# A new opening for an adaLN block with linear attention and a table-coded FFN

**Profiler page.** How to read it: one execution, slowest core, us unless ns; L and a number is a source line. 1 busy time by engine, 2 the same in 40 slices (tenths; PEclk the granted TensorE clock), 3 DMA queues, 4 the chain that set the end, 5 groups by cost and what they waited for, 6 DMA issues and landing times.

```text
span 1291.1 us, 14367 instructions
## 1 busy us (share of the span) xinstructions
PE 1188.0 (92%) x5528; PEld 569.4 (44%) x5528; DVE 745.4 (58%) x1106; ACT 392.3 (30%) x608; POOL 356.6 (28%) x344
## 2 busy tenths in 40 slices
PE   4499699889999798796999999999999999999998
PEld 4255345444554343342444444444444444444443
DVE  2449789998856467976788698987621110010010
ACT  0224355645663532313233242433223210000000
POOL 1101000000030533525355263644523221111111
PEclk9889899999999899898999999999999999999999
DMA  9413111121201342121032131212121244444441
GB/s 326 130 33 110 66 65 35 64 98 66 74 25 65 119 165 99 57 90 66 29 107 80 66 106 72 77 69 106 39 106 48 77 179 153 153 153 153 153 153 65
DMA packets 52229, 125.79 MB, mean 97 GB/s; under 512 B 5216, under 2 KB 15456, under 8 KB 47040
## 3 DMA queue, kind: packets, MB, share of 16 engines
q1 hardware_dynamic: 52160, 124.87, 27.7%
HBM read 77.15 MB, written 47.71 MB: 97 GB/s over the span
## 4 chain that ended last, share of the span: by engine, by line
PE 64%; DVE 16%; issue 11%; ACT 4%; POOL 4%; DMA 1%; POOLq 0%; SPq 0%; DVEq 0%; ACTq 0%
PE bank L1128 20%; PE bank L1129 20%; PE bank L1130 20%; DVE look_buf L893 3%; DVE w_ffn L893 2%; DVE look_buf L890 1%; DVE arena L890 1%; PE bank L1247 1%; PE bank L1136 1%; DVE qp L921 1%; DVE shared L912 1%; ACT h L592 1%; ACT h_f L593 1%; DMA xg<-in_x 1%; PE bank L1281 1%
## 5 line engine op out<-in xcount | busy, mean ns | idle before, releaser
L1128 PE MATMUL bank<-h,w_ffn 128*128 128x512 f16 (+1 forms) x528 | 203.3, 385 | 23.8 <-DVEq L906 12.5
L1129 PE MATMUL bank<-h,w_ffn 128*128 128x512 f16 (+1 forms) x528 | 202.8, 384 | 0.0
L1130 PE MATMUL bank<-h,w_ffn 128*128 128x512 f16 (+1 forms) x528 | 202.4, 383 | 0.0
L544 POOL TENSOR_TENSOR shared<-hid_f,shared 128x512 f16<-128x512 f32 (+1 forms) x88 | 112.7, 1281 | 311.8 <-ACT shared L716 311.8
L1062 DVE SCALAR_TENSOR_TENSOR hid_f<-bank,sc,shared 128x512 f32<-128x512 f32 (+1 forms) x88 | 65.8, 748 | 151.2 <-PE bank L1130 114.1
L1069 DVE SCALAR_TENSOR_TENSOR shared<-bank,sc,gb_row 128x512 f32<-128x512 f32 x32 | 24.0, 751 | 215.6 <-PE bank L1130 215.6
L1128 PE MATMUL bank<-w_ffn 128*128 128x512 f16 (+1 forms) x352 | 136.3, 387 | 0.9 <-DVE hid_f L1062 0.9
L716 ACT ACTIVATE shared<-hid_f 128x512 f16<-128x512 f32 (+1 forms) x88 | 55.4, 630 | 267.1 <-DVE hid_f L1062 267.1
L1129 PE MATMUL bank<-w_ffn 128*128 128x512 f16 (+1 forms) x352 | 136.2, 387 | 0.0
L1130 PE MATMUL bank<-w_ffn 128*128 128x512 f16 (+1 forms) x352 | 136.2, 387 | 0.0
L1128 PE MATMUL bank<-arena,h 128*128 128x512 f16 x256 | 101.4, 396 | 7.9 <-issue 6.5
(11 more groups left out here) (183 smaller groups left out, 2029.5 us busy)
## 6 DMA issues: line engine op xcount, KB each, us to landing
hid_dram<-shared SPq DMA_DIRECT2D x80, 256.0 KB, 2.0
w_ffn<-hid_dram SPq DMA_DIRECT2D x8, 2560.0 KB, 9.6
xg<-in_x SPq DMA_DIRECT2D x16, 1024.0 KB, 7.2
qp_dram<-qp SPq DMA_DIRECT2D x8, 1024.0 KB, 4.9
x_dram<-xg SPq DMA_DIRECT2D x8, 1024.0 KB, 4.1
xg<-x_dram SPq DMA_DIRECT2D x8, 1024.0 KB, 4.8
out<-xg SPq DMA_DIRECT2D x7, 1024.0 KB, 11.4
qp<-qp_dram SPq DMA_DIRECT2D x6, 1024.0 KB, 5.2
```

Of the source, the lines that this page charges most:

```text
L544: pool.tensor_tensor(hid[0:m, e % HIDS, 1], hid_f[0:m, e % 2], hid[0:m, e % HIDS, 0], ALU.subtract).then_inc(hid_done, 1)
L1128: pe.matmul(dst, a_hi, b_hi, start=first, stop=False)
L1129: pe.matmul(dst, a_hi, b_lo, start=False, stop=False)
L1130: last = pe.matmul(dst, a_lo, b_hi, start=False, stop=end)
```

**Starting point.**

| What | Value |
|---|---|
| time, median of 3 | 1290.37 us |
| profiled execution: its own time, its span | 1292.91 us, 1291.1 us |
| PE busy over the span | 1188.0 us (92%) |
| DVE busy, POOL busy | 745.4 us (58%), 356.6 us (28%) |
| PE busy, 0 to 40 us (four stretches of 10) | 2.53, 10.00, 1.25, 3.63 us |
| DMA traffic, 10 to 20 us | 390 GB/s |
| 100 to 140 us: PE busy, DVE busy | 34.78 us, 39.41 us |
| 140 to 180 us: PE busy, DVE busy | 34.08 us, 27.98 us |
| 580 to 620 us: PE busy, DVE busy | 27.54 us, 26.24 us |
| idle of PE at the gate products, released by DVE (580 to 620 us) | 12.5 us, once |
| chain of waits: a piece at 421.22 us, put down to "issue" | 6.98 us |

**Task.**

```python
mod = (silu(c) @ wmod).reshape(2, 6, 1, 512)     # x: (2, 2048, 512) float32
sa, ca, ga, sb, cb, gb = mod[:, 0..5]            # ga, gb: at least 0.25 in size, sign kept
h = layernorm(x) * (1 + ca) + sa
q, k, v = h @ q_w.T + q_b, ...                   # 16 heads of 32
qp, kp = elu(q) + 1, elu(k) + 1
attn = (qp @ (kp.T @ v)) / (qp @ kp.sum() + 1e-6)
x = x + ga * (attn @ o_w.T + o_b)
h = layernorm(x) * (1 + cb) + sb
x = x + gb * ((silu(h @ lut[gate_idx].T) * (h @ lut[up_idx].T)) @ lut[down_idx].T)
```

**Modification.** GpSimd's `all_max` goes. In its place TensorE multiplies the per-partition maxima, broadcast, by the identity, so every partition gets all 128 values in PSUM, and VectorE takes their maximum (`amax`). Scale and shift become two row products with `silu(c)` repeated over 32 columns, are turned back by transposes, and the gates one tiled product of four 32-row parts, spread by `head_out` in stage 1 and not in stage 0. Loads are put in another order: x and the k weights first, the gates' parts and the later rows last. The first projection waits for h chunk by chunk. The maxima of the two attention matrices move as well (`m_largest`), the second three slots earlier on VectorE. The cut diff:

```diff
-            load_mod(1)
-            load_mod(0)
-            sp.dma_start(xg[:, 0], xv[0]).then_inc(x_in[0], 16)
-            sp.dma_start(raw[0], chunked(kwT)).then_inc(raw_in[0], 16)
-            load_mod(2)
-            sp.dma_start(raw[1], chunked(vwT)).then_inc(raw_in[1], 16)
-            for row, src in ((kb_row[:], kb), (vb_row[:], vb), (obga[:, 0], ob), (obga[:, 1], ob)):
-                sp.dma_start(row, src.partition_broadcast(P)).then_inc(rows_in, 16)
-            sp.dma_start(qb_col, qb).then_inc(rows_in, 16)
-            sp.dma_start(raw[2], chunked(qwT)).then_inc(raw_in[2], 16)
-            load_mod(5)
-            sp.dma_start(xg[:, 1], xv[1]).then_inc(x_in[1], 16)
-            load_mod(4)
-            load_mod(3)
...
+            sp.dma_start(xg[:, 0], xv[0]).then_inc(x_in[0], 16)
+            sp.dma_start(raw[0], chunked(kwT)).then_inc(raw_in[0], 16)
+            load_mod(1)
+            load_mod(0)
+            sp.dma_start(raw[1], chunked(vwT)).then_inc(raw_in[1], 16)
+            sp.dma_start(raw[2], chunked(qwT)).then_inc(raw_in[2], 16)
+            load_row(kb_row[:], kb).then_inc(rows_in, 16)
+            sp.dma_start(qb_col, qb).then_inc(rows_in, 16)
+            load_two(0)
+            sp.dma_start(xg[:, 1], xv[1]).then_inc(x_in[1], 16)
+            load_mod(4)
+            load_mod(3)
+            load_two(1)
+            load_mod(2)
+            load_mod(5)
+            load_two(2)
+            load_row(vb_row[:], vb).then_inc(late_in, 16)
+            for b in range(BATCHES):
+                load_row(obga[:, b], ob).then_inc(late_in, 16)
+            sp.wait_ge(mrows_done, 1)
+            for j in range(6, FC - 1):
                 load_gate_up(j, idx_in[3])
...
+                    sp.wait_ge(g_done, 1)
+                    sp.wait_ge(consts, 3)
+                    load_gate_up(FC - 1, idx_in[3])
...
-            def all_max(n, count):
-                pool.wait_ge(maxed, count)
-                pool.partition_all_reduce(c1(C_AMAX + n), c1(C_MAX + n), P, RMAX).then_inc(reduced, 1)
-                pool.wait_ge(reduced, count)
...
+            norm(0, stats_done, ve_done, rstd_done, nmr_done)
+            link(pool.memset(head_out[:], 0.0))
...
-            all_max(S_LUT, 1)
-            norm(0, stats_done, ve_done, rstd_done, nmr_done)
-            all_max(S_K, 2)
-            all_max(S_H1, 3)
-            all_max(S_V, 4)
             for c in range(KC):
                 h_lo_a(0, 0, c)
-            pool.wait_ge(h_done, 8)
-            all_max(S_Q, 5)
-            def h2_max():
-                pool.wait_ge(xn_done, 4 * 1 + 4)
...
-                pool.wait_ge(cols_done, 2)
+                pool.wait_ge(g_done, 1)
...
-                                 7: [lambda: qn_lo(0, 2), lambda: qn_lo(0, 3), lambda: all_max(S_M0, 7)]}, M_LATE)
+                                 7: [lambda: qn_lo(0, 2), lambda: qn_lo(0, 3)]}, M_LATE)
...
+            def g_copy():
+                act.wait_ge(g_done, 1)
+                act.activation(g_row, bank[0][:], ACT.Copy).then_inc(g_read, 1)
...
+            def amax(n, count, src):
+                dve.wait_ge(reduced, count)
+                dve.tensor_reduce(c1(C_AMAX + n), src, AX.X, ALU.max).then_inc(amax_done, 1)
+                dve.wait_ge(amax_done, count)
...
-                dve.wait_ge(reduced, count)
+                amax(n, count, bank[6][:, 0:P])
...
+            def mod_rows(i, n):
+                rows = 2 * HEAD
+                dve.wait_ge(mrows_done, i + 1)
+                dve.tensor_scalar(mod_row[i][0:rows], bank[MROW_BANK[i]][0:rows], head_sum[0:rows, 0:1], None, ALU.add).then_inc(mrow_done, 1)
+                dve.wait_ge(mrow_done, i + 1)
+                dve.tensor_reduce(c1(C_MAX + n)[0:rows], mod_row[i][0:rows], AX.X, ALU.max, apply_absolute_value=True).then_inc(maxed, 1)
+            def mod_scale(i, n, count):
+                rows = 2 * HEAD
+                cols = bank[MCOL_BANK[i]]
+                amax(n, count, cols[:, KC * rows:(KC + 1) * rows])
                 pow2(n)
                 link(dve.tensor_scalar(c1(C_SPLIT), c1(C_INV + n), 2.0 ** 8, None, ALU.mult))
-                link(dve.tensor_scalar(modm[:, s:s + 2].rearrange("p a b c -> p (a b c)"),
-                                       mods[:, s:s + 2].rearrange("p a b c -> p (a b c)"), c1(C_SPLIT), None, ALU.mult))
+                dve.wait_ge(mcols_done, i + 1)
+                src = cols[:, 0:KC * rows].rearrange("p (k s b r) -> p s k b r", k=KC, s=2, b=BATCHES)
+                for w in range(2):
+                    link(dve.tensor_scalar(modm[:, 2 * i + w], src[:, w, :, :, 0], c1(C_SPLIT), None, ALU.mult))
...
+            dve.wait_ge(silu_done, 1)
+            silu_flat = silu_c.rearrange("p k b -> p (k b)")[:, :, None]
+            dve.tensor_copy(silu_m.rearrange("p k (b r) -> p (k b) r", b=BATCHES), silu_flat.to_broadcast([P, KC * BATCHES, HEAD // BATCHES])).then_inc(rep_done, 1)
+            dve.tensor_copy(silu_r, silu_flat.to_broadcast([P, KC * BATCHES, HEAD])).then_inc(rep_done, 1)
...
+            link(dve.tensor_reduce(c1(C_AMAX + S_LUT), lut_f, AX.X, ALU.max, apply_absolute_value=True))
...
+            weight(0, S_K, N_K, C_INV_K)
+            dve.wait_ge(consts, 1)
+            mod_rows(0, S_H1)
+            mod_scale(0, S_H1, N_H1)
...
+                if g == 0 and o == 0:
+                    for k, pair in enumerate(pairs):
+                        pe.wait_ge(h_done, 4 + k + 1)
+                        last = three(bank[2][:], [pair], k == 0, k == KC - 1)
+                    last.then_inc(proj_done, 1)
+                else:
+                    three(bank[2 + o % 4][:], pairs).then_inc(proj_done, 1)
...
+                    pe.wait_ge(h_f_done, 4 * 7 + 3 + 4)
+                all_max(N_M0 + b, S_M0 + b, bank[0][:, 0:P])
             def z_sum(n):
...
-            def columns(slot, s):
-                pe.wait_ge(mod_in[s], 16)
+            def all_max(count, n, dst, rows=P):
+                pe.wait_ge(maxed, count)
+                pe.matmul(dst, c1(C_MAX + n)[0:rows].to_broadcast([rows, P]), ident[0:rows, 0:rows], start=True, stop=True).then_inc(reduced, 1)
+            def small_rows(dst, tiles, done):
+                for k in range(KC):
+                    for i, (weights, m) in enumerate(tiles):
+                        if k == 0:
+                            pe.wait_ge(mod_in[m], 16)
+                        last = pe.matmul(dst[HEAD * i:HEAD * i + HEAD], weights(k), mod_raw[m][:, k], start=(k == 0), stop=(k == KC - 1),
+                                         tile_position=(0, HEAD * i), skip_group_check=True)
+                last.then_inc(done, 1)
+            def mod_rows(i, scale, shift):
+                small_rows(bank[MROW_BANK[i]], [(lambda k: silu_m[:, k], scale), (lambda k: silu_m[:, k], shift)], mrows_done)
+            def mod_turn(i):
+                rows = 2 * HEAD
+                pe.wait_ge(mrow_done, i + 1)
                 for c in range(KC):
-                    at = (slot % 2 * KC + c) * BATCHES
-                    for k in range(KC):
-                        last = pe.matmul(bank[COL_BANK[slot // 2]][:, at:at + BATCHES], mod_raw[s][:, k, c * P:(c + 1) * P], silu_c[:, k],
-                                         start=(k == 0), stop=(k == KC - 1), skip_group_check=True)
-                if slot % 2:
-                    last.then_inc(cols_done, 1)
-            def row(i, s):
-                pe.wait_ge(mod_in[s], 16)
-                for k in range(KC):
-                    last = pe.matmul(bank[ROW_BANK[i]][:], silu_cr[:, k, i % 2], mod_raw[s][:, k],
-                                     start=(k == 0), stop=(k == KC - 1))
-                last.then_inc(rows_done, 1)
-            pe.wait_ge(silu_done, 1)
-            columns(0, 1)
-            columns(1, 0)
+                    last = pe.transpose(bank[MCOL_BANK[i]][:, c * rows:(c + 1) * rows], mod_row[i][0:rows, c * P:(c + 1) * P], ident[0:rows, 0:rows])
+                last.then_inc(mcols_done, 1)
+            def mod_max(i, count, n):
+                rows = 2 * HEAD
+                all_max(count, n, bank[MCOL_BANK[i]][:, KC * rows:(KC + 1) * rows], rows)
+            def g_rows():
+                pe.wait_ge(h_f_done, 4 + 3 + 4)
+                small_rows(bank[0], [(lambda k, b=b: silu_r[:, k * BATCHES + b], m) for m in (2, 5) for b in range(BATCHES)], g_done)
+            def row(i):
+                if i == 0:
+                    pe.wait_ge(g_read, 1)
+                    pe.wait_ge(h_f_done, 4 + 4 + 4)
+                if i >= 2:
+                    pe.wait_ge(rows_read, i - 1)
+                rows = slice(HEAD * i, HEAD * i + HEAD)
+                pe.matmul(bank[(i + 1) % 2][:], head_out[rows], g_row[rows], start=True, stop=True,
+                          tile_position=(HEAD * i, 0)).then_inc(rows_done, 1)
             pe.wait_ge(pool_step, 2)
+            all_max(N_K, S_K, bank[6][:, 0:P])
+            pe.wait_ge(rep_done, 2)
```

(146 more changed lines are left out.)

32 lines of the change are left out of this document (5 added, 27 removed).

**Outcome.** The edit saved 3.4% of the run time.

| What | Before | After |
|---|---|---|
| time, median | 1291.01 us (4 runs, 1290.29 to 1292.86) | 1246.32 us (4 runs, 1245.79 to 1247.33) |
| ratio after to before | | 0.9656, 95% interval 0.9641 to 0.9670 |
| span of the profiled execution | 1291.1 us | 1244.0 us |
| first projection product on TensorE | 61.92 us | 27.84 us |
| VectorE begins the stage statistics, stage 0 | 73.25 us | 44.64 us |

The account below looks back on a forecast made before the run. GpSimd's pauses were taken to hold back the chain. Gains of 33 us (opening), 9 us (at 139 us) and about 9 us (two later pauses) make 51 us, less 1 us for extra hops: 1240 us, range 1226 to 1256.

Parts of the forecast that it names:

- The main cause: On GpSimd, alternating between a power (LayerNorm's rstd) and an all-partition maximum costs 6 to 15 us standing still each time.
- the 15.5 us ahead of the first norm: GpSimd's idle time before the norm at 31.3 us, read as a standstill that goes with the maxima.
- The opening: Start of kernel up to TensorE's first projection product: from 61.9 us to near 29 us, 33 us earlier.
- the shift of VectorE: In the opening, VectorE begins the stage statistics near 40 us, not at 73.2 us, also 33 us earlier.
- Less TensorE work adds little, as VectorE sets the pace there.: Less TensorE work for rows and columns adds little; VectorE is 98% busy from 100 to 140 us.
- The pause at 139 us: GpSimd's later 9.6 us standstill in the chain; 9 us of it forecast as gain.
- The two late pauses: GpSimd standstills of 7.0 us at 421 us and 5.7 us at 603 us; about 9 of 12.7 us gained.
- The load order: Loads at the start: x, k weights, scale and shift land by about 15 us, 1 MB taking about 2.7 us.

**Why the prediction was right, and where its steps were off.**

The prediction was 1240 us, range 1226 to 1256 us, and the kernel took 1246.32 us against 1291.01 us: a gain of 44.7 us where 50 us was forecast. The main cause was named rightly. That the sum came so near is in part luck: one step was put at next to nothing and gave 7.8 us in the first stage, and three others gave less than forecast.

**The main cause.** In the kernel before, GpSimd did both ordinary elementwise work and all-partition maxima, and eight of the changes from one to the other stood on the path as 5.7 to 10.7 us in which it waited for nothing that the profile shows. With the five opening maxima alone back on GpSimd the changed kernel took 1271.3 us, 25 us more; with the two late ones alone back, and their scale steps at the old places, 1254.6 us, 8.3 us more. The other way round, the kernel before with only the maxima taken off GpSimd gained 26.7 us of the 44.7 us. And when the maxima stayed on GpSimd but the low halves of the first h, which stood between them, went to VectorE, the time fell from 1271.3 us to 1253.5 us. The prediction had read this from the idle times put down to "issue", and that held, with two flaws. It read the 15.5 us ahead of the first norm as one pause, but 4.7 us of it were the wait for VectorE's statistics. And it named LayerNorm's power as the other half of the alternation; a pause of 7.0 us also stood ahead of a plain subtraction, the first low half of h, with no power near it.

The second cause is the new products for scale, shift and gates, with the chunked wait. With the maxima off GpSimd and the old load order in both runs, they took the time from 1265.7 us to 1249.2 us.

The Trainium skill, in GPSIMD Engine Reference, Instruction dispatch, says that the first call of a freshly loaded GpSimd kernel pays about 6 us for loading its code, with no instruction in the profile for it. This case's traces agree for the way into a reduction where GpSimd waited for nothing else (5.5 to 6.4 us, and 9.5 us the first time in the kernel before). They show such a pause again at every change between a reduction and ordinary arithmetic, and the way back took 6.7 to 11.1 us. That the time goes into loading code is the page's account; what these runs show is the change of kind and its price.

**The opening.** Forecast: 33 us, at TensorE and at VectorE alike, with VectorE's stage statistics near 40 us. Measured: 34.1 us at TensorE's first product (61.9 to 27.8 us), but only 28.6 us at VectorE (73.3 to 44.6 us). With the maxima alone moved it was 21.7 us and 16.8 us; the rest came with the new products, the chunked wait and the load order. The step that failed is the shift of VectorE. The q maximum is spread by a product that stands behind two projections in TensorE's queue, and VectorE waited 3.0 us for it; the second half of the v weights' split took 3.1 instead of 2.35 us beside two low halves on GpSimd that took 2.2 and 3.2 instead of 1.15 us. The Trainium skill, in SBUF — State Buffer, Who interferes with whom, says that a VectorE instruction with two SBUF inputs and a GpSimd instruction that reads SBUF hold each other up; these two did, by those numbers.

**"Less TensorE work adds little, as VectorE sets the pace there."** This failed. The first stage, from VectorE's statistics to those of the next, took 62.7 us before and 54.8 us after. Before, TensorE was busy 59.1 us of it and VectorE 49.8 us; after, TensorE 40.1 us and VectorE 51.4 us. By these shares TensorE set the pace there before, and VectorE only after. The stretch read for VectorE's pace (100 to 140 us) began too late: from 60 to 100 us VectorE was busy only 19 of 40 us before. With only the maxima moved the stage took 64.7 us, and with all but the load order changed 54.7 us, so 10 us hang on the new products and their places. The chunked first projection has no share in them: with h waited for as a whole again the stage took 53.8 us, though the kernel took 4.2 us more, as VectorE began the stage 3.7 us later. The products were not run alone. Part of the 10 us may be TensorE's clock, which was granted at 0.84 of full speed in this stage with only the maxima moved and at 0.88 with all but the load order changed; how they divide is open.

**The pause at 139 us.** Forecast 9 us, measured about 4: the gain grew from 36.5 us at stage 1 to 39.1 us at stage 2 and 40.3 us at stage 3. Stage 1 took 43.2 us before, with TensorE busy 33.2 us of it, and 40.5 us after, with TensorE busy all the time. The pause of 9.6 us went, and TensorE's own work came next as the limit. A piece of the chain is what was waited for; what it gives back ends at the next limit.

**The two late pauses.** Forecast 9 us of 12.7, measured about 7: the gain was 40.1 us when VectorE began stage 6 (at 347 us of before), 39.9 us at its first product of the gate stages, 40.7 us at 600 us and 47.3 us at 613.5 us. But the division was off. The pause at 421 us gave nearly nothing, and the one at 603 us gave 7.4 us, more than its own 5.7 us; its maximum left GpSimd and its scale step moved three slots earlier together. The first is seen in the timeline of the changed kernel:

```profile
382.12 0.19 POOL L454 TENSOR_SCALAR sc<-mv 128x4 f32<-128x4 f32 x1 [42.15 <-DVE mv L1024]
...
396.91 0.77 ACT L583 ACTIVATE h<-bank,modm 128x512 f16<-128x512 f32 x1
...
403.85 0.59 PE L1128 MATMUL bank<-h,w_ffn 128*128 128x512 f16 x1 [2.99 <-POOL h L516]
```

The norm came 7 us sooner after its statistics, but ScalarE makes h only after the last q activations in its own queue, at 396.9 us. Before, it did so at 437.0 us, the same 40 us later that everything was, and had stood only 0.8 us for it. All but that of the pause had been hidden behind ScalarE.

**The load order** was counted inside the opening. With the old order put back alone the kernel took 1249.2 us, 2.8 us more, and not the 5.1 us by which x comes later: the modulation parts are waited for in either order.

**What to carry to other kernels.**

On GpSimd, idle time put down to "issue" between an all-partition reduction and ordinary elementwise work was a cost of the change of kind, not of the instruction: look at the order of kinds on that engine, and take out one kind or put those of one kind in a row. Not every "issue" is such a cost: the 8.99 us of TensorE in the changed kernel is a wait for work of others that the chain does not name. A small all-partition maximum is a 128-column product with the identity and a 0.3 us reduction on VectorE, if the product gets a place in TensorE's queue ahead of long work. A pause in the chain is worth at most the distance to the next wait, so look at what stands in the other in-order queues at that place before counting it. And read which engine sets the pace in the very stage that changes, not in the one behind it.

**What was not expected of the hardware.**

- The return from a reduction to ordinary GpSimd work is longer than the way in: 11.1 us and 10.9 us against 6.4 us and 6.0 us in the chain of the run with the opening maxima put back.
- Not all other work pays it: in the kernel before, two memsets followed a reduction at once, and the pause (9.58 us) came only ahead of the next norm, at 139 us.
- On the way back the pause is not overlapped with a wait: with the late maxima put back, the norm followed 6.65 us of "issue" after its statistics, though GpSimd had been idle for 34.9 us ahead of it (41.52 us in all, less the pause).
- On the way in it can be. In the kernel before, the reduction for the second scale and shift followed 0.2 us after VectorE's maximum, which ended at 97.33 us:

```profile
97.55 1.75 POOL L456 PARTITION_ALL_REDUCE sc<-sc  x1 [11.15 <-DVE sc L765]
99.36 1.51 POOL L527 MEMSET w_ffn<- 128x1024 uint32 x1
```

- What sets the two apart can be seen in the kept trace of GpSimd's sequencer, which the views show only as short pieces named POOLq: two MODIFY_POOL_CONFIG instructions stand at the head of every pause. In the kernel before they come at 421.17 us, after the wait for the statistics, but at 86.80 us ahead of the wait for VectorE's maximum. The changed kernel has them once, at 1.69 us, and there the next instruction follows within 0.1 us.
- A GpSimd subtraction of 128x512 took 1.15 us by itself and 2.2 and 3.2 us beside VectorE's split of the v weights, whose second half took 3.12 us instead of 2.35 us.
